# Scratch copy of y: [channel][row][column] before, [row][channel][column with mirrored edges] after

## The chip, the cores and the metric

One Trainium2 chip, 8 cores, one program. The input is a batch of 8 images of 64 channels x 256 x 256 in float32, and each core works on one image; the cores exchange nothing. The metric is device time of the slowest core in microseconds: the median of 3 runs before the change is 1642.81 us (1642.66 to 1645.63).

## The reference, cut to what matters

Two layers follow each other. Layer 0 is a window-attention block with a feed-forward part and a depthwise 3x3 convolution; layer 1 builds a 3x3 filter per group of 8 channels from the mean of its input and applies it, with the edges reflected:

```python
# layer 0, x_hw is the residual stream (B, H, W, C)
x_hw = x_hw + proj(window_attention(layernorm(x_hw)))          # called x1 in the kernel
ffn  = gelu(layernorm(x_hw) @ ffn_w1 + ffn_b1) @ ffn_w2 + ffn_w2_b
xc   = depthwise_conv3x3(x_hw, dw_w, zero padding) + dw_b
y    = x_hw + ffn + xc                                         # called f, then y
# layer 1
lf   = tanh(bn(mean(y over the image) @ conv_w.T))             # 8 groups x 9 taps
xp   = pad(y, 1 on each side, mode='reflect')
low  = sum over the 9 taps of xp shifted * lf[group, tap]
out  = (low * (inside_all + 1) - inside_all * mean(y)) * lamb_l + y * (lamb_h + 1)
```

Reflection by one column means: the column left of column 0 is column 1, and the one right of column 255 is column 254. The filter needs the mean over the whole image, so layer 1 can't begin before layer 0 has ended.

## The kernel before, in words

An image is cut into an upper and a lower half of 128 rows. In layer 0 the partitions are (half, channel): 64 partitions for the channels of the upper half, 64 for those of the lower. 16 tiles of 8 rows run one after the other, written out in software pipeline by hand: while tile T's attention runs in eight "rounds" i, the norms of tile T+1 and the convolution of tile T-1 are worked in between. Each engine has its own program, and semaphores order them.

Per tile, f collects x1, the feed-forward result and the convolution, in one of two buffers (f_ring, 9 rows of 256 columns; row 0 is carried over from the tile before). In round 5 of the next tile ScalarE adds the bias in place (`finish_y`, L823 to L833) and sums for the mean; in round 6 it sends the 8 rows to HBM (`send_y`, `store_y`), one DMA of 128 partitions x 8 KB. ScalarE issues this DMA on its own queue. The scratch tensor y_dram is [128 = half and channel][128 rows][256 columns].

In layer 1 the partitions are the 128 rows of a half, and the filter over rows is a banded matrix on TensorE. The channels are taken in 8 groups of 8. `load_rows` (L303 to L305) turns the tensor on the way in: partition = row, and for it 8 pieces of 256 columns, one per channel, go to columns 1 to 256 of 258-column lines in rows_in (a ring of 4 groups). GpSimd then copies columns 2 and 255 into the edges of the lines (L437, L438), and TensorE waits for it:

```python
            for g in range(G):
                wait_rows(pool, g)
                y = y_rows[g % YRING]
                nc.gpsimd.tensor_copy(y[:, :, :, 0:1], y[:, :, :, 2:3]).then_inc(S["e_edge"], 1)
                nc.gpsimd.tensor_copy(y[:, :, :, LINE - 1:LINE], y[:, :, :, LINE - 3:LINE - 2]).then_inc(S["e_edge"], 1)
```

SyncE issues all loads of y and all stores of the output on one queue, in this order. When tile 14's rows are in HBM: six early loads, rows 0 to 111 (upper half) or 16 to 111 (lower half) of groups 0 to 2. When the last y row is in HBM: nine late loads for the missing rows of groups 0 to 2 (L305, three a group), two loads for group 3, then six small DMAs for the rows at the seam between the halves and at the middle (L328 to L333). Then for each group g: wait until VectorE is done with it (e_done), 16 stores to the output (`store_rows`, L335 to L343: 2 x 2 x 4 pieces of rows, 4 channels each; group 7 is stored in two steps, 32 DMAs), then two loads for group g+4, and after groups 2 and 3 the stores of the seam and middle rows.

Per pair of channels ScalarE writes y * (lamb_h + 1) + const to the output buffer (L946, L950), TensorE makes the 3x3 sums in PSUM (L765, 12 matmuls a pair), and VectorE adds the two (L1381). There are two output buffers (rows_out, ORING = 2): ScalarE waits before group g for the stores of group g-2. VectorE computes the seam rows and the middle rows by itself (`seam_rows`, `mid_rows`) between the results of groups 0/1 and 1/2.

Between the layers stands a serial passage: VectorE's last convolution taps and the correction of the lower half's first row (`last_rows`, y_top), the last bias activation on ScalarE, the last store, the late loads, and beside them the mean, the tanh and the banded matrices.

Of the kernel before, what the change touches and what calls it, by code (L numbers as in the profile page):

```python
# [12 lines left out]
C = 64  # L13
WS = 8
# [82 lines left out]
def bass_window_block(nc, a, out):  # L97
    with ExitStack() as ctx:
# [73 lines left out]
        f_last = sb("f", [128, WS + 1, IMG])  # L172
        f_ring = (f_last, rows_in[:, 8960:8960 + (WS + 1) * IMG].rearrange("p (r w) -> p r w", w=IMG))
# [4 lines left out]
        y_top = sb("y_top", [128, IMG])  # L178
# [18 lines left out]
        def f_of(t):  # L197
            return f_ring[(t - LAST) % 2]

        by_c = sb("by_c", [128, 3, C])  # L200
# [18 lines left out]
        y_dram = nc.dram_tensor("y_scratch", [128, HROWS, IMG], F32, kind="Internal").ap()  # L219
# [6 lines left out]
            f_ready conv_dve conv_pool conv_last product x1_shift f_shift f_centre y_done y_stored seam_x y_top_kept y_top_done  # L226
            last_row seam_y last_tile_acc last_row_acc mean_ready lf_mm lf_act lf_dve sh_spread sh_mm const_ready
            band_step e_band e_edge e_mm e_high e_done e_early e_late0 e_late1 e_late2 e_loaded0 e_loaded1 e_loaded2 e_loaded3 e_stored0 e_stored1
# [39 lines left out]
        def _(sp):  # L268
# [40 lines left out]
            sp.wait_ge(S["y_stored"], 16 * LAST)  # L309
# [6 lines left out]
            sp.dma_start(y_dram[lower, 0, :], y_top[lower, :]).then_inc(S["seam_y"], 16)  # L316
            sp.wait_ge(S["y_stored"], 16 * (TILES + 1))
# [8 lines left out]
            sp.wait_ge(S["y_done"], TILES)  # L326
            sp.wait_ge(S["last_row_acc"], 1)
            sp.dma_start(y_seam[upper, 0:2, 1:257], f_last[upper, WS - 1:WS + 1, :]).then_inc(S["seam_loaded"], 16)  # L328
            sp.dma_start(y_seam[lower, 0, 1:257], f_last[upper, WS, :]).then_inc(S["seam_loaded"], 16)
            sp.dma_start(y_seam[upper, 2, 1:257], y_top[lower, :]).then_inc(S["seam_loaded"], 16)  # L330
            sp.dma_start(y_seam[lower, 1, 1:257], y_top[lower, :]).then_inc(S["seam_loaded"], 16)
            sp.dma_start(y_seam[lower, 2, 1:257], y_dram[lower, 1, :]).then_inc(S["seam_loaded"], 16)
# [109 lines left out]
        def _(pe):  # L442
# [1009 lines left out]
```

## Time and profile before

| | |
|---|---|
| median of the runs | 1642.81 us |
| profiled execution | 1645.04 us, span of its slowest core 1643.2 us |
| spans of the cores | 1632.7 to 1643.2 us |
| PE, DVE, ACT, POOL busy | 82%, 65%, 58%, 35% of the span |
| DMA | 43558 packets, 71.71 MB, 39156 of them under 2 KB |

The page shows one execution on the slowest core. PE is TensorE, DVE VectorE, ACT ScalarE, POOL GpSimd; SPq and ACTq are the queues on which SyncE and ScalarE issue DMAs. L12 is line 12 of the kernel. Times are microseconds from the start of the span; "x" is the number of instructions that a row sums up. A DMA row's time on SPq or ACTq is that of its issue, not of the transfer.

### The profile page before, as it was taken

What the parts mean: (1) busy time and instruction counts of PE and PEld (TensorE: products, weight loads), DVE (VectorE), ACT (ScalarE), POOL (GpSimd) and SP (SyncE); (2) the same over time, 40 slices, a digit from 0 to 9 for tenths busy, and PEclk for the clock granted to TensorE, in tenths of its full rate; (3) what the DMA queues carried; (4) which work ended last, traced back from release to release, by engine and by line L of the source; (5) the groups of instructions that cost most, each with busy time, mean ns of one, the idle gap of its engine ahead of it and who ended that gap; (6) DMA issues with size and microseconds to landing.
All of it is one profiled execution on the core that took longest, in us unless ns stands there. A gap on an engine that the chain in (4) does not pass through costs nothing.

```text
span 1643.2 us, 41218 instructions; the slowest of 8 cores (1632.7 to 1643.2 us)
## 1 busy us (share of the span) xinstructions
PE 1344.0 (82%) x18106; PEld 667.4 (41%) x18106; DVE 1066.2 (65%) x1846; ACT 958.6 (58%) x1386; POOL 581.8 (35%) x271
## 2 busy tenths in 40 slices
PE   2588979898888889897989798888979897955983
PEld 1254534444353535353444444353535353422331
DVE  4355666757584857566675758584867667677852
ACT  0426656565666665665656575666666665633664
POOL 1112352525261625345252535161625435330000
PEclk9788999999998999899999999998999899976897
DMA  1000000101000000001010100000000000054896
GB/s 46 27 2 29 2 27 2 49 2 48 6 28 27 28 27 28 27 12 43 2 53 1 53 2 32 22 28 27 28 27 28 27 2 27 2 150 90 241 281 165
DMA packets 43558, 71.71 MB, mean 44 GB/s; under 512 B 4716, under 2 KB 39156, under 8 KB 39412
## 3 DMA queue, kind: packets, MB, share of 16 engines
q1 hardware_dynamic: 39692, 52.14, 11.3%
q10 hardware_dynamic: 3688, 16.93, 2.6%
q8 instruction: 144, 2.36, 0.6%
q14 instruction: 34, 0.28, 0.1%
HBM read 34.84 MB, written 33.62 MB: 42 GB/s over the span
## 4 chain that ended last, share of the span: by engine, by line
PE 51%; DVE 35%; issue 4%; SPq 4%; ACT 2%; DMA 1%; ACTq 1%; POOL 1%; DVEq 0%; POOLq 0%
PE ps L654 9%; PE ps L473 8%; PE ps L667 7%; DVE f L1089 5%; DVE rows_in L1089 5%; PE ps L512 4%; PE ps L573 4%; DVE den_t L1199 3%; PE ps L537 3%; DVE den_b L1201 3%; SPq L342 3%; DVE mx L1072 3%; DVE den_t L1197 3%; PE ps L522 3%; PE ps L543 2%
## 5 line engine op out<-in xcount | busy, mean ns | idle before, releaser
L381 POOL TENSOR_TENSOR rstd<-var,half_neg 128x32 f32<-128x32 f32 x32 | 174.0, 5439 | 319.2 <-DVE var L1054 319.2
L868 ACT ACTIVATE rows_in<-ps 128x512 f32<-128x512 f32 x256 | 139.0, 595 | 228.2 <-PE ps L573 227.9
L1072 DVE TENSOR_REDUCE mx<-ps 128x8 bf16<-128x512 f32 x256 | 167.1, 685 | 79.1 <-PE ps L543 78.5
L919 ACT ACTIVATE rows_in<-ps,hidden 128x512 f32<-128x512 f32 x256 | 156.8, 687 | 87.9 <-PE ps L654 87.8
L417 POOL TENSOR_TENSOR rows_in<-rows_in,z 128x1024 f32<-128x1024 f32 x32 | 87.7, 2742 | 220.1 <-ACT z L858 212.8
L793 ACT ACTIVATE rows_in<-ps,vecs,qmask 128x512 f32<-128x512 f32 x128 | 99.5, 778 | 110.1 <-PE ps L512 108.0
L654 PE MATMUL ps<-z,w 64*128 64x512 f32 x512 | 154.0, 728 | 7.3 <-DVE z L1152 7.3
L573 PE MATMUL ps<-rows_in 32*64 32x128 f32 x4096 | 155.5, 293 | 0.0
L417 POOL TENSOR_TENSOR f<-f,z 128x1024 f32<-128x1024 f32 x28 | 78.2, 2792 | 185.5 <-ACT z L858 184.4
L1089 DVE SCALAR_TENSOR_TENSOR f<-x,channels,f 128x1024 f32<-128x1024 f32 x72 | 129.9, 1816 | 0.2
L573 PEld LDWEIGHTS ps<-rows_in 32*64 32x64 f32 x4096 | 122.2, 143 | 14.7 <-issue 3.1
L605 PE MATMUL ps<-o_sb,heads 128*128 128x256 f32 x256 | 89.0, 429 | 46.7 <-DVE o_sb L1204 18.5
L537 PE MATMUL ps<-bias_g,ident_bf 128*128 128x512 bf16 x256 | 88.7, 402 | 45.7 <-DVE mx L1072 41.7
L1089 DVE SCALAR_TENSOR_TENSOR rows_in<-rows_in,channels 128x1024 f32<-128x1024 f32 x64 | 122.3, 1911 | 0.0
L667 PE MATMUL ps<-rows_in,hidden 128*64 128x512 f32 x512 | 121.6, 607 | 0.0
L491 PE MATMUL ps<-rstd_rows,pick_row 128*128 128x512 bf16 x128 | 49.6, 456 | 87.4 <-DVE rstd_rows L1060 77.3
L765 PE MATMUL ps<-rows_in,v 64*64 64x512 f32 x768 | 92.5, 639 | 17.8 <-DVE rows_out L1381 12.5
L566 PE MATMUL ps<-mx_t,pick_max 128*128 128x128 bf16 x1024 | 102.8, 225 | 0.0
L561 PE MATMUL ps<-bias_s,twice 128*128 128x512 f16 x256 | 100.2, 391 | 1.4 <-ACT rows_in L868 1.0
L566 PEld LDWEIGHTS ps<-mx_t,pick_max 128*128 128x128 bf16 x1024 | 81.1, 100 | 46.8 <-issue 8.8
L1197 DVE STREAM_TRANSPOSE den_t<-ps 128x256 f32<-128x256 f32 x128 | 56.6, 442 | 55.4 <-PE ps L595 55.3
L401 POOL TENSOR_TENSOR rows_out<-rows_out,b_p 128x2048 f32<-128x2048 f32 x16 | 57.6, 3600 | 96.2 <-DVE rows_in L1083 52.2
(202 smaller groups left out, 2547.7 us busy)
## 6 DMA issues: line engine op xcount, KB each, us to landing
rows_out<-in_x SPq DMA_DIRECT2D x16, 1024.0 KB, 4.6
out<-rows_out SPq DMA_DIRECT2D x56, 192.0 KB
rows_in<-y_scratch SPq DMA_DIRECT2D x10, 1024.0 KB, 9.3
y_scratch<-f ACTq DMA_DIRECT2D x8, 1024.0 KB, 4.1
y_scratch<-rows_in ACTq DMA_DIRECT2D x7, 1024.0 KB, 3.9
rows_in<-y_scratch SPq DMA_DIRECT2D x3, 896.0 KB, 12.5
rows_in<-y_scratch SPq DMA_DIRECT2D x3, 768.0 KB, 16.3
out<-rows_out SPq DMA_DIRECT2D x28, 60.0 KB
```

The lines of the kernel that those rows point to most:

```text
L381: return tt(rstd[:], var[:], half_neg[:], ALU.pow).then_inc(S[signal], 1)
L417: tt(fr, fr, products[n % 4], add).then_inc(S["conv_pool"], 1)
L473: mm(ps[:, NORM_BANK[kind, t, k], :], mean_all[:], rhs, start=True, stop=True).then_inc(S["ln_mm"], 1)
L537: mm(ps[:, s_bank + s, :], ident_bf[:], bias_g[:, hp:hp + 1, :].broadcast_to([128, 8, 64]), start=True, stop=False, skip_group_check=True)
L566: mm(ps[:, s_bank + hp, 128 * w4:128 * w4 + 128], pick_max[:, w // 8, hp, w % 8, :], mx_t[:], start=False, stop=False, skip_group_check=True)
L573: last = mm(ps[h, s_bank + hp, 128 * w4:128 * w4 + 128], k2[rows, w, :], q2[rows, w, :, :].rearrange("p h n -> p (h n)"), start=False, sto ...
L654: mm(ps[:, f_banks[j], :], w_1[h, 128 * hc:128 * hc + 128], z2[h, BANK * k:BANK * k + BANK], start=True, stop=True).then_inc(S["f1_mm"], 1)
L667: last = mm(ps[h, k % 2, :], w_2[:, hc, :], hid[:, k % 2, j, :], start=(hc == 0), stop=(hc == HC - 1))
L868: actf(prob[:, 2 * (i % 2) + hp, :], ps[:, s_bank + hp, :], ACT.Exp).then_inc(S["exp_done"], 1)
L919: actf(hid[:, k % 2, j, :], ps[:, f_banks[j], :], ACT.Gelu, bias=b_1[:, j // 2:j // 2 + 1]).then_inc(S["gelu_done"], 1)
L1072: V.tensor_reduce(mx[:, 8 * n:8 * n + 8], ps[:, s_bank + n % 2, :].rearrange("p (w m) -> p w m", w=8), AX.X, ALU.max).then_inc(S["guard_ma ...
L1089: return V.scalar_tensor_tensor(dst, src[:, t // 3:t // 3 + rows, t % 3:t % 3 + IMG], taps0[:, t:t + 1], dst, ALU.mult, ALU.add)
```

## The change

y_dram becomes [half][row][channel][258 columns]: each line of a row and channel carries its mirrored edge columns. Stores of y are cut in two (one for each half, since the halves are now the outer dimension) and write 64 x 8 lines of 1032 bytes each. Loads of y bring, for a row, 8 channels x 258 columns = 8256 bytes that lie together in HBM and in rows_in. The f buffers get lines of 258 columns; f_of gives columns 1 to 256 of them, as before. ScalarE fills the two edge columns after the bias (`mirror`), waiting for its own bias activation first, and the store waits for that (y_edged). GpSimd's copies in layer 1 are gone, TensorE waits for the loads directly. VectorE's edge copies in seam_rows and mid_rows are gone, one for y_top is added. The load of the middle rows is cut in two.

```diff
-        f_last = sb("f", [128, WS + 1, IMG])
-        f_ring = (f_last, rows_in[:, 8960:8960 + (WS + 1) * IMG].rearrange("p (r w) -> p r w", w=IMG))
+        f_lines = (sb("f", [128, WS + 1, LINE]), rows_in[:, 8960:8960 + (WS + 1) * LINE].rearrange("p (r w) -> p r w", w=LINE))
+        f_ring = tuple(f[:, :, 1:LINE - 1] for f in f_lines)
+        f_last = f_ring[0]
...
-        y_dram = nc.dram_tensor("y_scratch", [128, HROWS, IMG], F32, kind="Internal").ap()
+        y_dram = nc.dram_tensor("y_scratch", [2, HROWS, C, LINE], F32, kind="Internal").ap()
...
             def load_rows(g, r0, r1, s, signal):
-                src = y_dram[64 * s + CG * g:64 * s + CG * g + CG, r0:r1, :].rearrange("c r w -> r c w")
-                sp.dma_start(y_rows[g % YRING][r0:r1, s, :, 1:LINE - 1], src).then_inc(S[signal], 16)
+                src = y_dram[s, r0:r1, CG * g:CG * g + CG, :]
+                sp.dma_start(y_rows[g % YRING][r0:r1, s, :, :], src).then_inc(S[signal], 16)
...
-            for g in range(G):
-                wait_rows(pool, g)
-                y = y_rows[g % YRING]
-                nc.gpsimd.tensor_copy(y[:, :, :, 0:1], y[:, :, :, 2:3]).then_inc(S["e_edge"], 1)
-                nc.gpsimd.tensor_copy(y[:, :, :, LINE - 1:LINE], y[:, :, :, LINE - 3:LINE - 2]).then_inc(S["e_edge"], 1)
...
                     pe.wait_ge(S["e_band"], 3 * g + 3)
-                    pe.wait_ge(S["e_edge"], 2 * g + 2)
+                    wait_rows(pe, g)
...
             def store_y(row, src):
-                act.dma_start(y_dram[:, row:row + src.shape[1], :], src).then_inc(S["y_stored"], 16)
+                for s, h in halves():
+                    act.dma_start(y_dram[s, row:row + src.shape[1], :, :].rearrange("r c w -> c r w"), src[h]
+                                  ).then_inc(S["y_stored"], 16)
+
+            def mirror(lines):
+
+                return actf(lines[:, :, 0:LINE:LINE - 1], lines[:, :, 2:LINE - 2:LINE - 5], ACT.Copy)
...
                 actf(f[:, r0:WS, :], f[:, r0:WS, :], ACT.Identity, bias=b_y[:, 0:1],
                      accum_out=acc[:, T - 1:T]).then_inc(S["y_done"], 1)
+                act.wait_ge(S["y_done"], T)
+                mirror(lines_of(T - 1)[:, r0:WS, :]).then_inc(S["y_edged"], 1)
...
             act.wait_ge(S["last_row_acc"], 1)
-            act.wait_ge(S["y_stored"], 16 * LAST)
-            store_y(HROWS - 1, f_last[:, WS:WS + 1, :])
+            mirror(lines_of(LAST)[:, WS:WS + 1, :]).then_inc(S["y_edged"], 1)
+            act.wait_ge(S["y_edged"], TILES + 1)
+            act.wait_ge(S["y_stored"], 32 * LAST)
+            store_y(HROWS - 1, lines_of(LAST)[:, WS:WS + 1, :])
             send_y(TILES)
...
-                V.tensor_tensor(y_top[:], y_top[:], d_top[:], ALU.add).then_inc(S["y_top_done"], 1)
+                edge(V.tensor_tensor(y_top, y_top, d_top[:], ALU.add))
+                V.tensor_copy(y_top_line[:, 0:LINE:LINE - 1], y_top_line[:, 2:LINE - 2:LINE - 5]).then_inc(S["y_top_done"], 1)
...
-                edge(V.tensor_copy(y_seam[:, :, 0:1], y_seam[:, :, 2:3]))
-                edge(V.tensor_copy(y_seam[:, :, 257:258], y_seam[:, :, 255:256]))
...
-                edge(V.tensor_copy(y_mid[:, :, 0:1], y_mid[:, :, 2:3]))
-                edge(V.tensor_copy(y_mid[:, :, 257:258], y_mid[:, :, 255:256]))
```

## Rows read from the trace of the kernel before

**Rows 1.** The first line of the page.

```profile
span 1643.2 us, 41218 instructions; the slowest of 8 cores (1632.7 to 1643.2 us)
```

**Rows 2.** Timeline of SyncE's queue, 1400 to 1643 us: start, time, engine, line, operands, count.

```profile
1461.02 12.00 SPq L305 DMA_DIRECT2D rows_in<-y_scratch  x6
...
1510.57 5.20 SPq L305 DMA_DIRECT2D rows_in<-y_scratch  x11
...
1523.74 0.59 SPq L333 DMA_DIRECT2D x<-y_scratch  x1
1531.12 10.54 SPq L342 DMA_DIRECT2D out<-rows_out  x16
...
1543.99 12.41 SPq L342 DMA_DIRECT2D out<-rows_out  x16
...
1557.96 13.86 SPq L342 DMA_DIRECT2D out<-rows_out  x16
1571.86 1.51 SPq L305 DMA_DIRECT2D rows_in<-y_scratch  x2
...
1592.34 49.01 SPq L342 DMA_DIRECT2D out<-rows_out  x80
```

**Rows 3.** The same in two narrow stretches: three early loads, stores of group 6.

```profile
1461.02 1.54 SPq L305 DMA_DIRECT2D rows_in<-y_scratch  x3
...
1616.65 9.80 SPq L342 DMA_DIRECT2D out<-rows_out  x16
```

**Rows 4.** Timeline of ScalarE in layer 1; in brackets the idle time before and its end.

```profile
1544.22 0.81 ACT L946 ACTIVATE rows_out<-rows_in,by_c 128x512 f32<-128x512 f32 x1 [8.14 <-DMA out<-rows_out]
1545.06 1.64 ACT L950 ACTIVATE rows_out<-rows_in,by_c 64x512 f32<-64x512 f32 x2
...
1558.85 0.81 ACT L946 ACTIVATE rows_out<-rows_in,by_c 128x512 f32<-128x512 f32 x1 [4.64 <-DMA out<-rows_out]
```

**Rows 5.** Busy times by stretch: length, engines, TensorE clock, DMA share, GB/s.

```profile
1590.00:1603.00 13.00, 9.81 (x76) 4.02 (x80) 7.66 (x17) 9.53 (x12) 0.37 (x2) 0.87 1.00 303
```

**Rows 6.** DMA: queues (packets, MB, share), and an issue row (KB, us to landing).

```profile
q1 hardware_dynamic: 39692, 52.14, 11.3%
q10 hardware_dynamic: 3688, 16.93, 2.6%
...
y_scratch<-f ACTq DMA_DIRECT2D x1, 128.0 KB, 1.7
```

**Rows 7.** The chain of waits between the layers: start, time, what.

```profile
1506.66 3.89 DMA y_scratch<-f
...
1511.40 4.57 DMA rows_in<-y_scratch
...
1516.53 13.12 PE ps L765 x94
```

**Rows 8.** Timeline of VectorE, 1502 to 1557 us.

```profile
1502.60 0.42 DVE L1134 TENSOR_TENSOR y_top<-y_top,d_top 128x256 f32<-128x256 f32 x1
...
1532.67 0.16 DVE L1342 COPY x<-x 128x3 f32<-128x3 f32 x1
...
1537.76 5.35 DVE L1381 SCALAR_TENSOR_TENSOR rows_out<-ps,by_c,rows_out 128x512 f32<-128x512 f32 x8
...
1551.86 5.35 DVE L1381 SCALAR_TENSOR_TENSOR rows_out<-ps,by_c,rows_out 128x512 f32<-128x512 f32 x8
```

**Rows 9.** Timeline of ScalarE and its queue between the layers.

```profile
1504.68 0.33 ACTq L776 DMA_DIRECT2D y_scratch<-f  x1
...
1508.74 0.20 ACT L936 ACTIVATE lf<-lf 72x1 f32<-72x1 f32 x1 [2.10 <-DVE lf L1313]
```

**Rows 10.** Timelines of ScalarE and TensorE in a middle tile.

```profile
1001.80 0.60 ACT L868 ACTIVATE rows_in<-ps 128x512 f32<-128x512 f32 x1
1010.17 1.09 ACT L868 ACTIVATE rows_in<-ps 128x512 f32<-128x512 f32 x2 [7.76 <-PE ps L573]
...
1005.97 0.78 PE L491 MATMUL ps<-rstd_rows,pick_row 128*128 128x512 bf16 x2 [2.96 <-DVE rstd_rows L1060]
```

More of the change, by code:

```diff
@@ L177, in bass_window_block @@
         x_last = sb("x_last", [128, 3, IMG + 2])
-        y_top = sb("y_top", [128, IMG])
+        y_top_line = sb("y_top", [128, LINE])
+        y_top = y_top_line[:, 1:LINE - 1]
         d_top = sb("d_top", [128, IMG])
@@ L198, in f_of, with lines_of @@
             return f_ring[(t - LAST) % 2]
+        def lines_of(t):
+            return f_lines[(t - LAST) % 2]
         by_c = sb("by_c", [128, 3, C])
@@ L315, in _ @@
             sp.wait_ge(S["y_top_done"], 1)
-            sp.dma_start(y_dram[lower, 0, :], y_top[lower, :]).then_inc(S["seam_y"], 16)
-            sp.wait_ge(S["y_stored"], 16 * (TILES + 1))
+            sp.dma_start(y_dram[1, 0, :, :], y_top_line[lower, :]).then_inc(S["seam_y"], 16)
+            sp.wait_ge(S["y_stored"], 32 * (TILES + 1))
             sp.wait_ge(S["seam_y"], 16)
@@ L325, in _ @@
                 load_rows(YRING - 1, 0, HROWS, s, f"e_loaded{YRING - 1}")
[L326 to L332, printed above, removed]
-            sp.dma_start(y_mid[:, :, 1:257], y_dram[:, MID - 2:MID + 2, :]).then_inc(S["seam_loaded"], 16)
+            sp.wait_ge(S["y_edged"], TILES + 1)
+            sp.dma_start(y_seam[upper, 0:2, :], lines_of(LAST)[upper, WS - 1:WS + 1, :]).then_inc(S["seam_loaded"], 16)
+            sp.dma_start(y_seam[lower, 0, :], lines_of(LAST)[upper, WS, :]).then_inc(S["seam_loaded"], 16)
+            sp.dma_start(y_seam[upper, 2, :], y_top_line[lower, :]).then_inc(S["seam_loaded"], 16)
+            sp.dma_start(y_seam[lower, 1, :], y_top_line[lower, :]).then_inc(S["seam_loaded"], 16)
+            sp.dma_start(y_seam[lower, 2, :], y_dram[1, 1, :, :]).then_inc(S["seam_loaded"], 16)
+            for s, h in halves():
+                sp.dma_start(y_mid[h, :, :], y_dram[s, MID - 2:MID + 2, :, :].rearrange("r c w -> c r w")
+                             ).then_inc(S["seam_loaded"], 16)
             def store_rows(g, turned, c0, c1):
@@ L775, in store_y @@
             def store_y(row, src):
-                act.dma_start(y_dram[:, row:row + src.shape[1], :], src).then_inc(S["y_stored"], 16)
+                for s, h in halves():
+                    act.dma_start(y_dram[s, row:row + src.shape[1], :, :].rearrange("r c w -> c r w"), src[h]
+                                  ).then_inc(S["y_stored"], 16)
+            def mirror(lines):
+                return actf(lines[:, :, 0:LINE:LINE - 1], lines[:, :, 2:LINE - 2:LINE - 5], ACT.Copy)
             act.wait_ge(S["ready"], 1)
@@ L833, in finish_y @@
                      accum_out=acc[:, T - 1:T]).then_inc(S["y_done"], 1)
+                act.wait_ge(S["y_done"], T)
+                mirror(lines_of(T - 1)[:, r0:WS, :]).then_inc(S["y_edged"], 1)
             def send_y(T):
-                act.wait_ge(S["y_done"], T)
-                f = f_of(T - 1)
+                act.wait_ge(S["y_edged"], T)
+                f = lines_of(T - 1)
                 if T == 1:
                     store_y(0, f[:, 1:WS, :])
-                    actf(y_top[:], f[:, 1, :], ACT.Copy).then_inc(S["y_top_kept"], 1)
+                    actf(y_top, f_of(0)[:, 1, :], ACT.Copy).then_inc(S["y_top_kept"], 1)
                 else:
@@ L886, in shift_f @@
                         if T >= 2:
-                            act.wait_ge(S["y_stored"], 16 * (T - 1))
+                            act.wait_ge(S["y_stored"], 32 * (T - 1))
                         actf(f_of(T)[:, 0, :], f_of(T - 1)[:, WS, :], ACT.Copy).then_inc(S["f_shift"], 1)
```

8 lines of the change are left out of this document (4 added, 4 removed).

## The prediction

> **What bounds the kernel now.** I read the page first: the span is 1643.2 us [rows 1], and this execution took 1645.0 us, so 1.8 us lie around the span. The median shown is 1642.8 us: what I work out against 1645.0 is 2.2 us less against the median. Then the timeline of SyncE's queue [rows 2], which computes nothing. Until 1510 us it hardly works: this is layer 0, in which TensorE and VectorE pass the work to each other. From 1531.12 us on it issues DMAs almost without a gap until 1641.35 us. This is layer 1: eight groups of 8 channels, each loaded by 2 DMAs, computed, and stored by 16 (the last by 32). The change touches both parts: it makes layer 0's store of y finer and layer 1's load of y coarser.
>
> In layer 1 the issue of 16 stores takes 10.54, 12.41 and 13.86 us for groups 0 to 2, and 80 DMAs (groups 4 to 7) take 49.01 us. Group 6, stored when no loads are left, took 9.80 us [rows 3]. The reader is to see the difference: behind two loads the stores are issued slower by 2 to 4 us. The early loads show the same more plainly: six took 12.00 us, the first three of them 1.54 [rows 2, 3], though a DMA of 512 pieces needs 0.59 us there when little is queued. The queue is held back by what lies in its rings. ScalarE then waits for the stores two groups back (8.14 us before group 2, 4.64 before group 3 [rows 4]), since there are two output buffers, and VectorE and TensorE wait for ScalarE. So a period of about 15 us a group is set by the queue: 16 stores, 2 loads (1.51 us), and the time in which the rings are full.
>
> In such a stretch the DMA share is 1.00 at 303 GB/s [rows 5]. Whether that is the engines' limit, the memory's, or only much in flight decides how much can be won.
>
> **The change, part by part.**
>
> *Loads of y, 25 DMAs.* Before, each partition takes 8 pieces of 1 KB; after, one of 8256 bytes. The price of a piece is in the queues' rows [rows 6]: q10 (nearly all 8 KB) used 2.6% of 16 x 1643.2 us for 16.93 MB, 40 us of one engine per MB; q1 used 11.3% for 52.14 MB, 57 us per MB. 16.8 MB of q1 (16 tiles of 1.05 MB) is x in 8 KB pieces; at 40 us that leaves 65 us per MB for 1 KB pieces. A group's load is 2.1 MB: 8.5 us before, 5.3 us after, over 16 engines. These busy times overlap, so they are upper bounds; the ratio is what I use. The number of pieces falls from 1024 to 128 a DMA. I take it that what fills the rings is their number, since three early loads went in at once and each later one had to wait for about one to drain ((12.00 - 1.54)/3 = 3.5 us). Then stores behind loads are issued nearly like those behind nothing: between 9.80 and 12.41 us, I take 10.6 where a load is in flight; and 0.9 for two loads (0.6 to 1.51).
>
> *Edge copies on GpSimd and VectorE.* 16 small GpSimd copies go. They lie between a landing and TensorE in group 0 alone: from 1515.97 to 1516.53 us, 0.55 us [rows 7]. Later groups' loads land well before they are needed. VectorE loses four copies of 0.2 us with their gaps in its two side sums: 0.4 us each in groups 1 and 2, on the way to those groups' last results, since behind each sum it has eight results to catch up on, 5.35 us [rows 8].
>
> *The last store of y, between the layers, is on the chain* [rows 7]. VectorE: y_top now waits for its sum and copies two columns, +0.3 us (0 to 0.5; the sum took 0.42, the copy of three columns 0.16 [rows 8]). ScalarE: after the bias come a wait for its own result and two mirrors of at most 16 elements a partition. The nearest row is the tanh of one column, 0.20 us [rows 9]; 0.5 us for both with their waits (0.3 to 1.0). The store of the last row was issued at 1504.68 us, beside the bias activation; now it stands behind the mirrors, as two DMAs, ahead of the main store: 0.33 + 0.6 = 0.9 us. The main store took 3.89 us, of which 1 MB at 40/16 is 2.6, and 1.3 the way there and back; with 1 KB pieces at 65/16 it is 4.2 + 1.3 = 5.5 us. Sum: 0.3 + 0.5 + 0.9 + 1.6 = +3.3 us (1.5 to 8; the high end is 1032-byte writes at twice the price). The tanh comes up to 0.9 us later by these issues, which the store's landing hides.
>
> *The late loads.* Group 0's three took 1510.57 to 1515.97, 5.4 us. After, each engine has one piece per DMA: issue of the first two 0.8 us, as before, and a landing between the smallest store's 1.7 us [rows 6] and the 4.57 of before; it is nearer the former, 2.4. So -2.2 us (-3 to 0).
>
> Layer 1 then starts at +3.3 - 2.2 - 0.55 = +0.5 us for TensorE, and at +1.1 us for ScalarE, which TensorE hides: group 0 is in the chain as 13.12 us of TensorE [rows 7].
>
> *Layer 0's stores and mirrors, 15 tiles.* ScalarE gets 0.3 to 0.5 us more ahead of the exps of round 6 (mirror and wait), and behind them a DMA issue of 0.95 us instead of 0.33. The exps of round 6 end at 1002.40 us; TensorE, which needs them for round 7, waits for rstd_rows until 1005.97 [rows 10]: 3.6 us of cover. The exps of round 7 come after 7.76 us of idle time, which covers the issues. GpSimd, ScalarE and VectorE write f with a row step of 258 for 256, as they do x1: 0. The early loads start some 2 us later and end earlier, with time until 1510 us. So 0, with an end at 0.3 us a tile, 4.5 us, for what I can't see (nor do I see a gain: no wait is taken away).
>
> At this point the Trainium skill speaks against the change: "DMA: Bandwidth & Descriptors", Rules for kernel authors, says that transfers to two partition halves run one after the other on the same engines, so that one of 128 partitions is to be used. By that rule the split wins nothing; I count nothing won, and one more issue.
>
> **The sum for layer 1** (before in brackets). A block of stores starts when its results are there and the queue is free. ScalarE needs 4 x 2.5 us a group, VectorE ends 0.8 later, and ScalarE starts 2.5 us after the end of the issue that frees its buffer (1556.40 to 1558.85 [rows 2, 4]).
> - Group 0: stores from 1531.1 to 1541.7, loads to 1542.6 (1543.9).
> - Group 1: results 1542.7 (1543.1), stores to 1553.3 (1556.4), loads to 1554.2.
> - Group 2: results 1556.4 (1557.2), since VectorE is late there, stores to 1567.0 (1571.8), loads and two seam stores to 1569.2.
> - Group 3: ScalarE from 1555.8 (1558.85), results 1566.6, stores 1569.2 to 1579.8, loads and the middle store to 1581.7 (1592.3).
> - Group 4: ScalarE from 1569.5, results 1580.3, stores 1581.7 to 1592.3.
> - Group 5: ScalarE from 1582.3, results 1593.1, stores to 1603.1.
> - Group 6: ScalarE from 1594.8, results 1605.6, stores to 1615.5 (1626.45).
> - Group 7: 32 stores in 14.9 us to 1630.4 (1641.35).
> That is 10.95 us less, with +0.5 at the start 10.5 us less. 1645.0 - 10.5 = 1634.5 us for a profiled execution, 1632 against the median.
>
> **Rivals.**
> A. The engines or the memory pace layer 1, not the issue. For it: 1.00 busy at 303 GB/s [rows 5], and the bytes stay. 4.13 MB a group at 303 GB/s are 13.6 us against a period of 15: 1.5 us in each of four groups, 6 less, 0.5 back at the start: 5.5 us, 1637 us. Against it: my groups of 12 us need 344 GB/s, 14% above this row, whose loads are of 1 KB pieces.
> The Trainium skill's "HBM Reference", Specifications (TRN2), gives about 358 GB/s to a core of a pair; by that a group would need 11.5 us, and this rival would not bind. No row shows it.
> B. The rings are held by bytes, not by pieces: loads in flight delay the stores as before, and only copies and issues go. 0.8 (VectorE) + 0.6 x 4 (issues) - 0.5: 2.7 us less, 1640 us. For it: the late loads, of 16 pieces an engine and DMA less than the early ones' 64, show no hold and so don't tell pieces from bytes.
> C. Slower: ScalarE in layer 0. Place: the exps of rounds 6 and 7 of 15 tiles. Price: 0.4 + 0.65 us a tile where both are exposed, 16 us, less 10.5: 1648 us. It decides from 0.7 us a tile. Against it are the idle times of [rows 10].
> D. The stores behind loads go as in an empty queue, ScalarE's wait shrinks too, and the last store costs nothing more: 9.8 for 10.6 us in four groups and 3 us at the start: 14 to 17 us less, 1627 us.
>
> **Numbers.** Forecast 0.5 (1629 to 1635), A 0.2, B 0.1, C 0.1, D 0.1. The range reaches over A to the edge of B, and into D: 1626 to 1640. A difference under 0.2% (3.3 us) can't be told from none: half of B lies there, C is slower. Faster 0.84, same 0.06, slower 0.10.
>
> **What would show it.** Stores of groups 1 and 2 issued in 10 to 11 us and ScalarE's waits for the buffers shorter by 2 to 3 us a group: my step holds. Issues still at 12 us or more with a DMA share near 1: A, if the GB/s are as before, or B. The main store before layer 1 should land 5 to 6 us after its first issue, and TensorE's first matmul of layer 1 come within 1.5 us of where it was. In a middle tile ScalarE's wait before round 7 should shrink by under 1.5 us, and the distance from tile to tile stay. The prediction is wrong if the tiles grow, or if layer 1 keeps its length.

## The result and the profile after

The changed kernel takes 1664.74 us (median of 4 runs, 1663.22 to 1674.93), the kernel before 1644.22 us in the same comparison (1642.66 to 1648.38): ratio 1.0128, 95% interval 1.0108 to 1.0149. It is 21 us slower; the forecast was 1632 us, faster. The profiled execution is one of 1663.22 us. In some executions of every kernel one die or both show a lower granted clock and the time is some per cent longer; all times and ratios here are those of the other executions.

The page of after, its slowest core (4); against [rows 1, 6]:

```profile
span 1661.1 us, 41186 instructions; the slowest of 8 cores (1651.6 to 1661.1 us)
...
q1 hardware_dynamic: 25308, 52.28, 11.0%
q10 hardware_dynamic: 18168, 17.06, 5.7%
```

The queues' packets and megabytes are what the change meant: fewer, larger pieces in SyncE's q1, and five times as many in q10, the store of y, whose time doubled. Groups of instructions by line in after, core 4 (count, busy us, mean ns of one, idle time before):

```profile
L1209 DVE COPY den_t<-den_r 128x256 f32<-128x256 f32 x128 | 113.7, 888 | 4.4
...
L423 POOL TENSOR_TENSOR f<-f,rows_in 128x1024 f32<-128x1024 f32 x28 | 61.1, 2182 | 20.1 <-ACT rows_in L865 18.5
```

The same groups of the kernel before, core 2:

```profile
L417 POOL TENSOR_TENSOR f<-f,rows_in 128x1024 f32<-128x1024 f32 x28 | 67.4, 2409 | 15.6 <-ACT rows_in L858 14.0
...
L1199 DVE COPY den_t<-den_r 128x256 f32<-128x256 f32 x128 | 57.1, 446 | 4.4
```

Two rows stand out that no step spoke of. VectorE's copy of the softmax denominators (den_t) takes 888 ns in the mean instead of 446, although nothing of it was edited. GpSimd's additions of 1024 elements became shorter, 2.18 us for 2.41.

To find where the 21 us lie I cut every core's timeline at two places. This gives three stages: layer 0, from the start of the first bias activation of f (tile 0, L832 before, L837 after) to the start of the last; the gap, from there to TensorE's first matmul of layer 1; layer 1, from there to the end of the span. Medians over the 8 cores, us:

| kernel | layer 0 | gap | layer 1 | span |
|---|---|---|---|---|
| before | 1212.0 | 12.0 | 123.9 | 1637.3 |
| after | 1225.8 | 18.8 | 122.9 | 1657.6 |
| difference | +13.8 | +6.8 | -1.0 | +20.3 |

The forecast for the same three: 0, about +0.5, and -10.95. All three missed, so each was tested by itself.

### The profile page after: what moved, and what is told of

The parts are those of the page before. It is cut to its first block, busy times and chain, and to the rows that moved or that the text cites. A ratio compares the mean times of both kernels' runs of the same rounds, so it can differ in the third digit from the quotient of the medians.

```text
span 1661.1 us, 41186 instructions; the slowest of 8 cores (1651.6 to 1661.1 us)
## 1 busy us (share of the span) xinstructions
PE 1317.8 (79%) x18059; PEld 662.5 (40%) x18106; DVE 1078.3 (65%) x1843; ACT 960.4 (58%) x1403; POOL 554.7 (33%) x255
## 4 chain that ended last, share of the span: by engine, by line
PE 48%; DVE 35%; issue 6%; SPq 5%; ACT 1%; DMA 1%; ACTq 1%; POOL 1%; another core or an unknown queue 0%; POOLq 0%; DVEq 0%
PE ps L653 9%; PE ps L472 7%; PE ps L666 7%; DVE den_t L1209 6%; SPq L348 4%; DVE f L1098 4%; PE ps L572 4%; PE ps L511 3%; DVE den_b L1211 3%; DVE mx L1081 3%; DVE rows_in L1098 3%; PE ps L536 3%; DVE den_t L1207 3%; PE ps L521 2%; PE ps L542 2%
## 5 line engine op out<-in xcount | busy, mean ns | idle before, releaser
L423 POOL TENSOR_TENSOR rows_in<-rows_in,z 128x1024 f32<-128x1024 f32 x32 | 81.9, 2558 | 215.9 <-ACT z L865 208.6
L572 PE MATMUL ps<-rows_in 32*64 32x128 f32 x4096 | 147.6, 282 | 0.0
L423 POOL TENSOR_TENSOR f<-f,z 128x1024 f32<-128x1024 f32 x28 | 73.2, 2613 | 187.7 <-ACT z L865 186.6
L572 PEld LDWEIGHTS ps<-rows_in 32*64 32x64 f32 x4096 | 116.4, 138 | 14.8 <-issue 3.1
L1209 DVE COPY den_t<-den_r 128x256 f32<-128x256 f32 x128 | 113.7, 888 | 4.4
L490 PE MATMUL ps<-rstd_rows,pick_row 128*128 128x512 bf16 x81 | 35.7, 479 | 101.5 <-DVE rstd_rows L1069 86.3
L1098 DVE SCALAR_TENSOR_TENSOR f<-x,channels,f 128x1024 f32<-128x1024 f32 x72 | 106.9, 1498 | 0.2
L565 PE MATMUL ps<-mx_t,pick_max 128*128 128x128 bf16 x1024 | 106.8, 231 | 0.0
L560 PE MATMUL ps<-bias_s,twice 128*128 128x512 f16 x256 | 105.2, 411 | 1.4 <-ACT rows_in L875 1.0
L1098 DVE SCALAR_TENSOR_TENSOR rows_in<-rows_in,channels 128x1024 f32<-128x1024 f32 x64 | 100.1, 1564 | 0.0
```

What stands on the lines that cost most here:

```text
L423: tt(fr, fr, products[n % 4], add).then_inc(S["conv_pool"], 1)
L565: mm(ps[:, s_bank + hp, 128 * w4:128 * w4 + 128], pick_max[:, w // 8, hp, w % 8, :], mx_t[:], start=False, stop=False, skip_group_check=True)
L572: last = mm(ps[h, s_bank + hp, 128 * w4:128 * w4 + 128], k2[rows, w, :], q2[rows, w, :, :].rearrange("p h n -> p (h n)"), start=False, sto ...
L1098: return V.scalar_tensor_tensor(dst, src[:, t // 3:t // 3 + rows, t % 3:t % 3 + IMG], taps0[:, t:t + 1], dst, ALU.mult, ALU.add)
L1209: o_chain(V.tensor_copy(by_token.rearrange("p b s d -> p (b s) d"), den_r[:].unsqueeze(2).broadcast_to([128, 16, HD])), (i, 3))
```

## Experiments: layer 0

**stride_only.** The kernel before with one edit:

```diff
-        f_last = sb("f", [128, WS + 1, IMG])
-        f_ring = (f_last, rows_in[:, 8960:8960 + (WS + 1) * IMG].rearrange("p (r w) -> p r w", w=IMG))
+        f_lines = (sb("f", [128, WS + 1, LINE]), rows_in[:, 8960:8960 + (WS + 1) * LINE].rearrange("p (r w) -> p r w", w=LINE))
+        f_ring = tuple(f[:, :, 1:LINE - 1] for f in f_lines)
+        f_last = f_ring[0]
```

> The kernel before, with the f buffers in lines of 258 columns and nothing else: the store of y then takes eight pieces of 1024 bytes a partition from SBUF but writes them to the old layout (8 KB together in HBM), in one DMA; no mirror, old loads. Theory S (the row step of f makes GpSimd's additions shorter, they start ahead of VectorE's copy of den_t, and VectorE waits for them): GpSimd's additions take about 2.2 us instead of 2.35 where nothing disturbs them, den_t<-den_r has a mean near 0.88 us instead of 0.45, and layer 0 (first to last bias activation) takes 1222 to 1227 us instead of 1209 to 1216. Rival M (ScalarE's mirror and the second DMA issue shift the tiles): additions and layer 0 as before, 1209 to 1216 us. For the store between the layers: if the number of pieces costs the time, it lands 7 us or more after its issue (3.9 before); if it is the 1032-byte lines off a 256-byte boundary, under 6 us. Layer 1 as before, 122 to 128 us.

**layout_only.** The other half: y_scratch ordered as in the change, but with lines of 256 elements, so that the loads still write pieces of 1 KB into SBUF; f and the edge copies as before:

```diff
-        y_dram = nc.dram_tensor("y_scratch", [128, HROWS, IMG], F32, kind="Internal").ap()
+        y_dram = nc.dram_tensor("y_scratch", [2, HROWS, C, IMG], F32, kind="Internal").ap()
...
-                act.dma_start(y_dram[:, row:row + src.shape[1], :], src).then_inc(S["y_stored"], 16)
+                for s, h in halves():
+                    act.dma_start(y_dram[s, row:row + src.shape[1], :, :].rearrange("r c w -> c r w"), src[h]
+                                  ).then_inc(S["y_stored"], 16)
```

> The kernel before, with y_dram as [half][row][channel][256 columns] and stores in two DMAs of 64 partitions with pieces of 1024 bytes; f stays contiguous, no mirror; loads read 8 KB together in HBM but write eight pieces of 1024 bytes a partition, and GpSimd fills the edges as before. Theory S: layer 0 stays at 1209 to 1216 us, den_t<-den_r near 0.45 us. Rival D (the finer stores disturb layer 0): 1222 us or more. The store between the layers: by piece count it lands some 7 to 9 us after its first issue, by alignment under 6. Layer 1: if the scattered reads (128 KB apart) cost time before, it gets shorter than 122 to 128 us by more than 3; if bytes or memory pace it, it stays.

Measured, each in one run: stride_only has layer 0 at 1226.2 us, gap 12.7, layer 1 125.5; layout_only 1209.5, 15.1 and 124.8 (1649.16 us). Layer 0's loss is the row step of f alone, as theory S said; most of the gap's comes with the layout. The last store lands 4.5 us after its issue in stride_only; layout_only's 6.8 us lies between its two forecasts. stride_only's own time, 1687.11 us, is not used: two of its cores reach the first bias activation some 25 us later than the other six, whose spans are 1650 to 1660 us.

What does a row step do? Tile 4 (counted from 0) in both kernels, VectorE and then GpSimd, core 4; columns are start, time, what. Before:

```profile
449.83 0.29 DVE L1199 COPY den_t<-den_r 128x256 f32<-128x256 f32 x1
450.16 0.45 DVE L1201 STREAM_TRANSPOSE den_b<-den_t 128x256 f32<-128x256 f32 x1
450.64 0.42 DVE L1204 TENSOR_TENSOR o_sb<-ps,den_b 128x256 f32<-128x256 f32 x1
450.98 2.45 DVE L1089 SCALAR_TENSOR_TENSOR f<-x,channels,f 128x1024 f32<-128x1024 f32 x1
...
454.11 0.29 DVE L1199 COPY den_t<-den_r 128x256 f32<-128x256 f32 x1
...
444.17 5.69 POOL L417 TENSOR_TENSOR f<-f,z 128x1024 f32<-128x1024 f32 x2 [26.93 <-ACT z L858]
449.94 2.41 POOL L417 TENSOR_TENSOR f<-f,rows_in 128x1024 f32<-128x1024 f32 x1
454.38 2.38 POOL L417 TENSOR_TENSOR f<-f,rows_in 128x1024 f32<-128x1024 f32 x1 [2.03 <-ACT rows_in L858]
```

After:

```profile
453.67 2.06 DVE L1209 COPY den_t<-den_r 128x256 f32<-128x256 f32 x1
455.76 0.45 DVE L1211 STREAM_TRANSPOSE den_b<-den_t 128x256 f32<-128x256 f32 x1
456.24 0.42 DVE L1214 TENSOR_TENSOR o_sb<-ps,den_b 128x256 f32<-128x256 f32 x1
456.58 1.27 DVE L1098 SCALAR_TENSOR_TENSOR f<-x,channels,f 128x1024 f32<-128x1024 f32 x1
...
458.54 2.00 DVE L1209 COPY den_t<-den_r 128x256 f32<-128x256 f32 x1
...
448.00 5.31 POOL L423 TENSOR_TENSOR f<-f,z 128x1024 f32<-128x1024 f32 x2 [27.50 <-ACT z L865]
453.39 2.18 POOL L423 TENSOR_TENSOR f<-f,rows_in 128x1024 f32<-128x1024 f32 x1
458.21 2.18 POOL L423 TENSOR_TENSOR f<-f,rows_in 128x1024 f32<-128x1024 f32 x1 [2.64 <-ACT rows_in L865]
```

Before, the copy starts 0.11 us ahead of GpSimd's third addition (449.83, 449.94) and takes 0.29 us. The transpose and the product behind the copy (0.45 and 0.42 us) run while the addition runs. Only the multiply-add behind them waits for it: 2.45 us instead of 1.27. After, the first two additions take 5.31 us for 5.69, so the third starts first, 0.28 us ahead of the copy (453.39, 453.67), and the copy ends 0.16 us after the addition does. So the transpose and the product, which ran beneath the addition before, now come behind it. TensorE needs this copy for the round's output. From copy to copy it is 4.28 us before and 4.87 after in round 0, 4.41 and 4.82 in round 1. In round 6 the copy is caught in every tile instead of in every other one. Over a tile's first seven rounds (tiles 4 to 7) that makes 34.0 us before and 35.1 after. From there to the next tile's first copy it is 54.3 and 54.4 us (means of tiles 1 to 13, medians of the cores): the loss, 1.2 us a tile, lies in these rounds.

So GpSimd's addition and VectorE's copy or multiply-add shut each other out, and who starts first decides; VectorE's transpose and its product, one input of which lies in PSUM, don't take part. The Trainium skill's "SBUF — State Buffer", section "SBUF: two separate sides", has this as a rule: the port pair that VectorE and GpSimd share is an exclusive lock, held for the whole instruction, and the other engine blocks. On VectorE's side it names only instructions in a 2-port mode, which a float32 copy within SBUF takes, and those with two SBUF inputs. The rows agree: 2.06 us of copy against 0.29 unblocked, and 0.45 and 0.42 us for the two that run during an addition.

**after_ordered.** If that is the cause, putting the order back wins the loss back. The kernel after and:

```diff
+                    if n in (2, 3, 7) and t < LAST:
+                        pool.wait_ge(S["o_step"], 4 * (QUADS * (t + 1) + {2: 0, 3: 1, 7: 6}[n]) + 3)
```

GpSimd's 3rd, 4th and 8th addition now wait for the copy of rounds 0, 1 and 6.

> The changed kernel with three waits added on GpSimd: the third, fourth and eighth addition of a tile's convolution wait until VectorE's copy den_t<-den_r of rounds 0, 1 and 6 is done. By theory S (whoever of the two starts first holds the other up for the whole instruction) the mean of den_t<-den_r falls from 0.89 to 0.3 us, each tile loses 1 to 2.5 us, and layer 0 takes 1207 to 1216 us instead of 1225.6: 10 to 18 us less than the changed kernel. By rival M nothing changes or it gets slower, since GpSimd starts later. Gap and layer 1 as in the changed kernel (19 and 120 to 127 us).

Measured: layer 0 1202.9 us, the mean copy 327 ns, 1638.68 us, ratio 0.9957 (0.9941 to 0.9972). Layer 0 falls by 22.9 us, beyond the forecast's 10 to 18 and below the 1212.0 of the kernel before: the shorter additions are worth something once the order is back. With three waits the changed kernel beats the one before.

**before_ordered.** The same three waits in the kernel before.

> The kernel before with three added waits in GpSimd's chain of additions (the 3rd, 4th and 8th addition of each half-tile chain wait for VectorE's den_t copy of rounds 0, 1 and 6). My theory: the copy and GpSimd's additions exclude each other, also in the kernel before, where every other tile's round 6 copy and some others are caught. Then the mean of the den_t copy falls from 0.46 us to about 0.33, layer 0 (first to last big bias activation) from 1212 to 1203-1207 us, and the time from 1643 to 1634-1639. Rival: in the kernel before, the order is already right and the added waits only delay GpSimd: layer 0 stays at 1212 us or grows, time 1643-1648.

Measured: the copies fall to 333 ns, yet layer 0 grows to 1218.7 us; ratio 1.0024 (1.0013 to 1.0036), 1651.6 us. My theory for this kernel fell and the rival held. Core 4, same stretch:

```profile
450.37 0.29 DVE L1201 COPY den_t<-den_r 128x256 f32<-128x256 f32 x1
...
451.52 2.76 DVE L1091 SCALAR_TENSOR_TENSOR f<-x,channels,f 128x1024 f32<-128x1024 f32 x1
...
454.96 0.29 DVE L1201 COPY den_t<-den_r 128x256 f32<-128x256 f32 x1
...
450.84 2.36 POOL L419 TENSOR_TENSOR f<-f,rows_in 128x1024 f32<-128x1024 f32 x1 [0.44 <-DVE den_t L1201]
```

The wait starts the addition 0.47 us after the copy's start instead of 0.11. The multiply-add behind it ends that much later, and the next copy comes 4.59 us after this one instead of 4.28. Rounds 0, 1 and 6 take 4.59, 4.60 and 4.58 us; without the waits they take 4.28, 4.42 and either 4.28 or 5.9, the same sum in the mean of the tiles. With 2.19 us additions (stride_ordered, below) the same waits give 4.41, 4.42 and 4.41: the order pays only with the shorter additions.

The rounds don't explain before_ordered's loss: a tile's first seven rounds are 34.0 us with and without the waits. It lies behind them, 54.7 us a tile instead of 54.3, where the granted clock differs from tile to tile. Core 4, tile 7, from 44 to 74 us after its first copy; columns: stretch, length, busy time of PE, PEld, DVE, ACT and POOL, granted clock, DMA share, GB/s. After, before_ordered and stride_ordered (below), in this order:

```profile
764.30:794.30 30.00, 24.83 (x232) 10.14 (x235) 16.46 (x31) 18.16 (x26) 5.44 (x1) 0.77 0.08 33
```

```profile
760.60:790.60 30.00, 25.25 (x243) 9.94 (x245) 15.86 (x30) 19.69 (x29) 5.44 (x1) 0.89 0.05 20
```

```profile
758.50:788.50 30.00, 25.52 (x256) 10.44 (x258) 15.70 (x29) 20.73 (x31) 5.44 (x1) 0.94 0.04 16
```

These tiles take 91.8, 88.7 and 86.5 us. They are picked to show the spread: the first is one of after's longest, the last one of stride_ordered's shortest. TensorE falls from 2.4 to 1.2 GHz in part of each; in after the granted clock is 0.50 from 768.3 to 770.3 us, and in the 4 us before that TensorE was busy for 1.6. On core 4 all 13 tile periods of before_ordered but the first and the last are 88.7 or 88.8; of those of stride_ordered three are 86.4 or 86.5, of the kernel before two 86.2, while after has none under 88.3 and three of 91.8 or more. In the mean of the 13 they are 88.2 us (before), 89.5 (after), 88.8 (before_ordered) and 87.9 (stride_ordered). A change of 0.3 us a round thus goes with 2 us more or less in single tiles, but with about 0.5 us a tile in the mean (before against before_ordered). That the waits' order causes the clock's is argued, not shown: no run changed the one without the other.

**f_offset.** Row step or start address? The kernel before with both f buffers one element later, lines still 256 apart:

```diff
-        f_last = sb("f", [128, WS + 1, IMG])
-        f_ring = (f_last, rows_in[:, 8960:8960 + (WS + 1) * IMG].rearrange("p (r w) -> p r w", w=IMG))
+        f_room = sb("f", [128, (WS + 1) * IMG + 2])
+        f_ring = tuple(f.rearrange("p (r w) -> p r w", w=IMG) for f in
+                       (f_room[:, 1:1 + (WS + 1) * IMG], rows_in[:, 8961:8961 + (WS + 1) * IMG]))
+        f_last = f_ring[0]
```

> The kernel before, f's lines at the row step of 256 elements, but both buffers starting one element (4 bytes) later, as in the kernel after. If the row step makes GpSimd's 1024-element additions shorter, they stay at 2.34 us, the den_t copies at 0.46 us and layer 0 at 1212 us. If the start address does it, they take 2.17 us, the copies 0.86 and layer 0 1225 us.

```profile
L419 POOL TENSOR_TENSOR f<-f,rows_in 128x1024 f32<-128x1024 f32 x28 | 67.0, 2393 | 15.6 <-ACT rows_in L860 13.9
...
L1201 DVE COPY den_t<-den_r 128x256 f32<-128x256 f32 x128 | 62.0, 484 | 4.4
```

These are its groups by line. The additions stay at 2.39 us, waits included (2.41 before), and layer 0 at 1213.8. It is the row step. Why four rows at a step of 258 are read or written faster than four at 256 isn't shown.

## Experiments: the gap

The chain of waits between the layers, after, core 4; against [rows 7, 9]:

```profile
1517.93 0.48 ACTq L776
...
1519.74 9.03 DMA y_scratch<-f
...
1529.60 4.54 DMA rows_in<-y_scratch
...
1534.28 12.76 PE ps L764 x88
```

ScalarE's mirrors and the last row's two issues put the main store 1.52 us later (its first issue 3.63 us after the bias's start for 2.11). The first load follows 9.8 us after that store's first issue (7.6 to 10.9 over the cores) instead of 3.9. The late loads give back 0.5 us.

The store was changed in four ways: pieces of 1 KB in SBUF, two DMAs for one, lines scattered over y_scratch, and 1032 bytes long at unaligned places. The runs separate them. Three more kernels: **after_onedma** (y_scratch as [row][half and channel][258], one DMA for 128 partitions; its loads, like after's, bring 8256 bytes a row), **after_aligned** (the same with lines 1280 bytes apart), and **rows_1024** (stride_ordered with [row][half and channel][256]):

```diff
-        y_dram = nc.dram_tensor("y_scratch", [2, HROWS, C, LINE], F32, kind="Internal").ap()
+        y_dram = nc.dram_tensor("y_scratch", [HROWS, 2 * C, LINE], F32, kind="Internal").ap()
...
-                for s, h in halves():
-                    act.dma_start(y_dram[s, row:row + src.shape[1], :, :].rearrange("r c w -> c r w"), src[h]
-                                  ).then_inc(S["y_stored"], 16)
+                act.dma_start(y_dram[row:row + src.shape[1], :, 0:LINE].rearrange("r c w -> c r w"), src
+                              ).then_inc(S["y_stored"], 16)
```

> The changed kernel with y_dram as [row][half and channel][258 columns], so that a store of y is one DMA of 128 partitions and no longer two of 64. Everything else as in the changed kernel. If the two halves cost only their second issue, the gap between the last bias activation and layer 1's first matmul falls from 19 us by 1 to 1.5 us, and the kernel is 1 to 1.5 us faster than the changed one, still 18 to 20 us slower than the kernel before. If the halves themselves are slow (64 partitions at a time), the gap falls by 4 us or more. Layer 0 stays near 1225 us by theory S; by rival M (issues of ScalarE) it falls by several us.

> The kernel after with the store of y as one DMA (as in after_onedma) and lines 1280 bytes apart in y_scratch, so that each piece of 1032 bytes starts at a multiple of 256 bytes. If the unaligned starts make the last store late, it lands within 6 us of its issue (8.6 in after_onedma). If the length of 1032 bytes (or the scatter) does it, it stays at 8 us or more. Layer 0 1225 us in both cases. Its loads bring 8 pieces of 1032 bytes a row instead of one of 8256: if pieces count in layer 1 it becomes longer than 122.4 us by 3 or more; by what the other runs show it stays within 2.

> As stride_ordered, but y_scratch is laid out by image row, channel, column with lines of 256 elements and no edge columns: the store of y writes pieces of exactly 1024 bytes, 128 KB apart within a channel and each at a multiple of 1024 bytes, in one DMA. In stride_ordered the same pieces lie one behind the other within a channel. If scattered writes make the last store late, it lands 7 us or more after its issue, the gap grows from 12.5 to 15 us or more and the time by 3 us. If the length of 1032 bytes and the unaligned starts do it, it lands after 4.5 us, the gap stays at 12.5 and the time within 1.5 us of stride_ordered's.

From the main store's first issue to the first load, median and range over the cores, us; and for comparison layer 0's 15 stores of each core, from first issue to last landing, median of all 120:

| kernel | pieces of the store | DMAs | last store | layer 0's stores |
|---|---|---|---|---|
| before | 8 KB, one behind the other | 1 | 3.9 | 4.1 |
| stride_only | 1024 bytes, one behind the other | 1 | 4.5 | 4.5 |
| rows_1024 | 1024 bytes, scattered, at multiples of 1024 | 1 | 4.6 (4.5 to 6.4) | 5.6 |
| after_aligned | 1032 bytes, scattered, at multiples of 256 | 1 | 5.9 (5.4 to 6.7) | 5.8 |
| layout_only | 1024 bytes, scattered, at multiples of 1024 | 2 | 6.8 (6.8 to 7.0) | 6.9 |
| after_onedma | 1032 bytes, scattered, 1032 apart | 1 | 8.6 (5.7 to 9.7) | 7.7 |
| after | the same | 2 | 9.8 (7.6 to 10.9) | 9.5 |

Smaller pieces cost 0.6 us, as one would hope. The scatter costs 0.1 in the last store's median, but 1.1 in layer 0's stores. Two DMAs for one cost 2.2 us with pieces of 1024 bytes (6.8 for 4.6; 1.3 in layer 0). The rule cited in the prediction, that two halves run one after the other, thus agrees: the split is not free. With 1032 bytes the 1.2 us between after and after_onedma isn't clear: after_ordered, loads_light and loads_from_sbuf have the same store as after, and their last stores take 8.2, 9.2 and 8.3 us. Length and unaligned starts together cost 4.0 us (8.6 for 4.6), of which after_aligned gets back 2.7. In layer 0 they cost 2.1 and it gets back all but 0.2, so there it is the unaligned starts, not the length. What is left of the last store's difference may be the last row's store: it is issued just ahead of the main one in after_onedma and after_aligned, but 2 us ahead in rows_1024.

As whole kernels, rows_1024 takes 1637.5 us, ratio 0.9953 (0.9933 to 0.9973), after_aligned 1662.03 in one run, and after_onedma 1661.9 us, ratio 1.0096 (1.0078 to 1.0113). after_onedma's gap is 17.0 us instead of 18.8, which lies between its two forecasts, and its layer 0 stays at 1225.7.

The Trainium skill's "DMA: Bandwidth & Descriptors", section "How a descriptor splits into AXI transactions", lets each transaction of up to 256 bytes start at a multiple of 256 only. It says so of reads; taken for these writes too, 1032 aligned bytes need 33 beats for 32 of 1024, and unaligned ones 33 to 40, at most a quarter more (an estimate from that page). The direction agrees (5.9 against 8.6 us), but the size doesn't: 8.6 is nearly twice 4.5, and in layer 0's stores 7.7 is a third more than 5.8. One thing more must be at work. The ranges are ranges of pairs: in after_onedma the stores of layer 0 land in 8.1 to 8.3 us on cores 0 and 1, 6.7 to 7.6 on 2 and 3, 5.0 to 5.1 on 4 and 5, and 8.5 to 8.7 on 6 and 7; in the kernel before in about 4 on all. Something that the two cores of a pair have in common seems to make these stores late. Whether it is a coincidence in time or the place of their buffers stays open; the traces of two cores can't be laid over each other.

## Experiments: layer 1

SyncE's queue in after, core 4; against [rows 2]:

```profile
1548.50 10.24 SPq L348 DMA_DIRECT2D out<-rows_out  x16
1558.78 2.02 SPq L310 DMA_DIRECT2D rows_in<-y_scratch  x2
1560.85 12.37 SPq L348 DMA_DIRECT2D out<-rows_out  x16
...
1574.16 13.15 SPq L348 DMA_DIRECT2D out<-rows_out  x16
...
1590.85 12.89 SPq L348 DMA_DIRECT2D out<-rows_out  x16
...
1605.55 53.86 SPq L348 DMA_DIRECT2D out<-rows_out  x80
```

The stores behind loads are issued as slowly as before. Group 4's begin 3.3 us sooner after layer 1's first matmul (69.0 us for 72.3, medians of the cores), but from there the last 80 take 52.0 us for 49.6, since group 4's own take 13.4 for 11.6. The stretches are as full (length, busy times, clock, DMA share, GB/s):

```profile
1560.00:1590.00 30.00, 27.68 (x260) 11.78 (x256) 22.81 (x53) 19.51 (x24) 0.00 (x0) 1.00 0.96 282
1590.00:1603.00 13.00, 8.89 (x60) 2.91 (x56) 6.71 (x13) 9.75 (x12) 0.00 (x0) 0.74 0.98 288
```

0.96 and 0.98 busy at 282 and 288 GB/s, against 1.00 at 303 [rows 5]. Two kernels ask what the loads cost there. **loads_light**: groups 4 to 7 load one channel of eight. **loads_from_sbuf**: their loads read from f's lines in SBUF. The edit of the second:

```diff
-                src = y_dram[s, r0:r1, CG * g:CG * g + CG, :]
+                src = y_dram[s, r0:r1, CG * g:CG * g + CG, :] if g < YRING else lines_of(LAST)[:, 0:CG, :]
```

> The kernel after, where the loads of y for groups 4 to 7 bring one channel of eight (1032 bytes a row instead of 8256, as many DMAs and pieces); the results of those groups are not the reference's. If bytes in flight pace layer 1 (its loads and stores share engines or memory), the stores behind these loads are issued in 10 to 11 us instead of 12.4 to 13.2 and layer 1 falls from 123 us to 105-115. If the issue of SyncE's DMAs alone paces it (16 or 32 stores a group), the block of 16 stores stays at 10 us at least and layer 1 falls by less than 5 us. If the number of pieces in the rings held it, nothing changes, since the pieces are as many.

> The kernel after, where the loads of y for groups 4 to 7 read as many bytes in as many pieces from another place in SBUF instead of from y_scratch in HBM; the results of those groups are not the reference's. If HBM's reads beside its writes pace layer 1, it falls from 123 us by 10 to 18 us, nearly as far as with light loads. If the DMA engines pace it by the bytes that they carry, it stays within 3 us.

loads_light, core 4, SyncE's queue and then one stretch:

```profile
1560.68 9.96 SPq L349 DMA_DIRECT2D out<-rows_out  x16
...
1573.59 10.18 SPq L349 DMA_DIRECT2D out<-rows_out  x16
...
1598.84 48.81 SPq L349 DMA_DIRECT2D out<-rows_out  x80
```

```profile
1560.00:1584.00 24.00, 21.67 (x207) 9.25 (x203) 20.86 (x45) 19.51 (x24) 0.00 (x0) 1.00 0.79 185
```

Same DMAs and pieces, 7.4 MB less: the stores go in 10 us instead of 12.4 to 13.2, and layer 1 takes 115.3 us instead of 122.9, at the upper edge of the forecast. It is the bytes. Reading them from SBUF makes layer 1 longer, 128.8 us, which neither theory had. Taking HBM's reads away doesn't help, so the DMA engines, SBUF's side or the writes to HBM are left; no run tells them apart. The floor below is the issue: 80 stores in 48.8 us are 0.61 us each.

Pieces do count a little. The seven kernels with loads of 1024-byte pieces (before, stride_only, layout_only, f_offset, before_ordered, stride_ordered, rows_1024) have layer 1 at 123.9 to 125.5, those with 8256-byte pieces (after, after_onedma, after_ordered) at 122.3 to 122.9, and after_aligned, 1032-byte pieces, 126.2. So big pieces win 1 to 3 us, with the edge copies gone too. That is near what one trace can tell: the repeat of stride_ordered has 124.2 us where the first had 125.4. It is the pieces' size in SBUF that counts, if any: layout_only and rows_1024 read 8 KB together from HBM and write 1 KB pieces, and gain nothing. I had expected under 2 for after_aligned against after_onedma; it was 3.8.

## A version that beats both

**stride_ordered**: the kernel before, f's lines at the step of 258, and the three waits. Run a second time as **stride_ordered2**.

> The kernel before with only f's lines at a row step of 258 elements, and the same three waits; y_scratch, its stores and loads as before. My theory: the row step makes GpSimd's additions shorter (2.17 us for 2.34) and only the lost order against VectorE made layer 0 longer; with the order put back layer 0 takes about 1203 us, and with the old store and loads the gap between the layers is 12.5 us and layer 1 124-125 us: 1629-1634 us, the best of all. Rival: the shorter additions win nothing beyond the order itself: layer 0 as in the kernel before with the waits, and the same time within 2 us. Rival 2: the gain of layer 0 is eaten by a later landing of the last store: gap 16 us or more, 1636 us or more.

> The kernel of the run stride_ordered once more (the kernel before, f's lines at a row step of 258 elements, three added waits of GpSimd), for a narrower interval. Expected: layer 0 1202.7 us, gap 12.5, layer 1 125 us, time 1635-1637 us where the kernel before takes 1643-1647, ratio 0.993 to 0.997. If the first run's gain was one of its chip alone, the ratio comes out at 0.998 or more.

GpSimd's timeline and the chain between the layers in stride_ordered, core 4:

```profile
450.26 2.19 POOL L420 TENSOR_TENSOR f<-f,rows_in 128x1024 f32<-128x1024 f32 x1 [0.81 <-DVE den_t L1202]
```

```profile
1495.12 4.42 DMA y_scratch<-f
```

The addition is short and waits for the copy, and the store lands almost as fast as before.

Layer 0 is 1202.7 us, the gap 12.5, layer 1 125.4, all close to the forecasts. The time is 1635.9 us in the second comparison against 1645.3, ratio 0.9943 (0.9925 to 0.9961), and 0.9950 (0.9930 to 0.9970) in the first. The first forecast's 1629 to 1634 us was too low (1635.51 to 1639.16). The kernel is 9 us below the one before and about 29 below the changed one. after_ordered comes to 0.9957: it loses 4.9 us in the gap to stride_ordered and gains 3.1 in layer 1 (1.9 against the repeat), and the intervals overlap. rows_1024 can't be told from it either.

## Why the prediction was wrong, step by step

- **"GpSimd, ScalarE and VectorE write f with a row step of 258 for 256, as they do x1: 0."** This step failed most, +13.8 us. The row step changed GpSimd's additions by 0.2 us, for the better, and by that the order in which it and VectorE take turns. I had looked at what each engine's own work would cost and not at what starts within 0.1 us of what: in the kernel before, copy and addition stand at 449.83 and 449.94. The allowance of 0.3 us a tile, for what I couldn't see, was a third of the 0.9 that it cost. Without this loss the rest of the sum, 6.8 us more and 1.0 less, would still have made the kernel slower.
- **Layer 0's mirrors and finer stores, 0**: held. after_ordered, which has them, and stride_ordered, which doesn't, have layer 0 at 1202.9 and 1202.7 us. So rival C's mechanism didn't occur; the time went beyond its 1648 us by another.
- **The last store, +3.3 us (1.5 to 8)**: the place was right, the size wrong. Mirrors and issues were priced at 1.4 us on ScalarE and measured 1.5. VectorE's 0.3 us measured 0.2 and lies ahead of the bias, in layer 0. The landing was priced at 5.5 us from loads of 1 KB pieces; it was 9.8. The term "1.6 piece price" measured 0.6 for the pieces as such (stride_only) and 5.3 more for unaligned starts, scatter and the second DMA. Together +7.4 us, inside the range but more than twice the forecast.
- **Late loads -2.2 and edge copies -0.55**: together -0.5. The loads land 4.54 us after issue, 4.57 before [rows 7]. The number of pieces doesn't set this; the smallest store, 1.7 us [rows 6], was the wrong row to be near to.
- **"I take it that what fills the rings is their number"**, -10.95 us: failed. Six early loads were issued in 4.1 us instead of 12.0, as that step wants, and with 1032-byte pieces again (after_aligned) in 12.9 (medians of the cores: 12.3 before, 3.2 after): for the loads' own issue it held. Yet the last landed 23.3 us after the first issue (24.6 before), and stores behind loads took 12.4 to 13.2 us where 10.6 was forecast. Layer 1 gave 1.0 us. Rivals A and B had this: bytes pace it. A's row, 303 GB/s [rows 5], was the better guide than the pieces, though neither A's 6 us nor B's 3.2 (0.8 + 0.6 x 4) came. B's count of pieces was also off: by the sizes of the loads it is 8 an engine for the late ones and 48 or 56 for the early ones, not 16 and 64.
- The sum: -10.5 us forecast, +20.3 in the medians of the cores' spans. Of these 31 us, 14 are the order of two engines, 6 the last store and the loads behind it, 10 layer 1.

## What to carry to other kernels

Before an edit that changes any duration on VectorE or GpSimd by a tenth of a microsecond, look in both timelines for instructions of the two that start close together: which one wins was worth 0.4 to 1.6 us each time here. If a shorter GpSimd instruction makes a kernel slower, hold it back with a wait on the VectorE instruction that it now overtakes, and check that the wait's own delay (0.36 us here) has room. Take the bytes and the share of a full stretch as the bound of a DMA-filled stage before the number of pieces, and keep a store that the chain waits for in one DMA, with pieces that start at multiples of 256 bytes.

## What the runs showed of the hardware

- GpSimd's addition of 4 rows of 256 f32 elements on 128 partitions takes 2.17 to 2.19 us where f's rows are 258 apart and 2.34 to 2.39 where they are 256 apart.
- VectorE's copy of 256 elements, 0.29 us, takes 2.0 us when such an addition started 0.3 us before it; its transpose (0.45 us) and its product with PSUM (0.42 us) run during such an addition.
- One-DMA stores of 1 MB in unaligned 1032-byte pieces landed in 5.0 to 8.7 us in the median, nearly alike within each pair of cores; in 8 KB pieces in about 4 on all cores. Scattered pieces of 1032 bytes at multiples of 256 landed in 5.8 us, of 1024 bytes in 5.6.
- Loads of 2.1 MB a group from SBUF instead of HBM made layer 1 6 us longer.
